# Whole-chunk transposed units, x loaded a second time, and three early pieces in the last pass

**Trace summary.** How to read it: one execution, slowest core, us unless ns; L and a number is a source line. 1 busy time by engine, 2 the same in 40 slices (tenths; PEclk the granted TensorE clock), 3 DMA queues, 4 the chain that set the end, 5 groups by cost and what they waited for, 6 DMA issues and landing times.

```text
span 627.2 us, 11002 instructions
## 1 busy us (share of the span) xinstructions
PE 585.5 (93%) x3484; PEld 256.3 (41%) x3485; DVE 347.2 (55%) x829; ACT 284.7 (45%) x699; POOL 275.5 (44%) x648
## 2 busy tenths in 40 slices
PE   5559999999999999999999999999999999999893
PEld 5224444444444444444444444434343233333231
DVE  3867899668777678776677776257750000000035
ACT  2556666667666666766657666221112200000011
POOL 0557997666666666666666666200000000003423
PEclk9799999999999999999999999999999999999998
DMA  8999999999999999999999996349999999999992
GB/s 309 422 416 414 417 416 416 416 417 416 417 417 417 419 417 417 418 416 418 419 416 417 418 417 253 134 150 423 420 424 419 423 420 423 420 424 419 423 419 103
DMA packets 41649, 244.58 MB, mean 390 GB/s; under 512 B 4624, under 2 KB 5008, under 8 KB 18448
## 3 DMA queue, kind: packets, MB, share of 16 engines
q1 hardware_dynamic: 41616, 244.20, 95.0%
HBM read 242.87 MB, written 1.31 MB: 389 GB/s over the span
## 4 chain that ended last, share of the span: by engine, by line
PE 50%; DMA 46%; DVE 2%; SPq 1%; ACT 1%; issue 1%; DVEq 0%
DMA scratch<-in_adj_rows 41%; PE acc L803 24%; PE acc L743 10%; PE bank_a L714 7%; PE bank_v L714 5%; DMA ring<-in_adj 4%; PE bank_y L688 1%; PE bank_v L844 1%; PE acc L852 1%; DVE matrices_sb L619 1%; PE bank_v L681 1%; ACT e_ht L522 0%; DVE matrices_sb L623 0%; SPq L308 0%; DVE xrow L667 0%
## 5 line engine op out<-in xcount | busy, mean ns | idle before, releaser
L406 POOL COPY scratch<-scratch 32x256 f32<-32x256 f32 x600 | 239.4, 399 | 142.5 <-PE bank_a L714 50.1
L466 ACT COPY scratch<-scratch 32x256 f32<-32x256 f32 x600 | 241.4, 402 | 76.6 <-PE bank_v L714 30.7
L743 PE MATMUL acc<-ring,y_sb 128*64 128x512 f32 x800 | 202.3, 595 | 0.4 <-ACT y_sb L479 0.4
L803 PE MATMUL acc<-ring,scratch 128*64 128x512 f32 x784 | 173.2, 595 | 4.1 <-DMA ring<-in_adj 3.5
L591 DVE STREAM_TRANSPOSE scratch<-ring 128x1024 f32<-128x1024 f32 x100 | 124.4, 1245 | 86.7 <-ACT scratch L466 52.6
L599 DVE COPY scratch<-scratch 32x256 f32<-32x256 f32 x400 | 166.1, 415 | 6.8 <-PE bank_a L714 1.3
L714 PE MATMUL bank_v<-scratch,e_ht 128*64 128x256 f32 x800 | 106.7, 391 | 13.1 <-DMA scratch<-in_adj_rows 11.1
L714 PE MATMUL bank_a<-scratch,e_ht 128*64 128x256 f32 x800 | 106.1, 386 | 4.8 <-DMA scratch<-in_adj_rows 3.3
L803 PEld LDWEIGHTS acc<-ring,scratch 128*64 128x64 f32 x784 | 54.8, 137 | 115.5 <-issue 106.6
L714 PEld LDWEIGHTS bank_v<-scratch,e_ht 128*64 128x64 f32 x800 | 54.8, 139 | 86.3 <-DMA scratch<-in_adj_rows 40.7
L714 PEld LDWEIGHTS bank_a<-scratch,e_ht 128*64 128x64 f32 x800 | 54.3, 138 | 80.2 <-DMA scratch<-in_adj_rows 35.8
(11 more groups left out here) (73 smaller groups left out, 192.0 us busy)
## 6 DMA issues: line engine op xcount, KB each, us to landing
ring<-in_adj SPq DMA_DIRECT2D x178, 1024.0 KB, 15.6
scratch<-in_adj_rows SPq DMA_DIRECT2D x100, 512.0 KB, 13.7
scratch<-in_adj SPq DMA_DIRECT2D x2, 1024.0 KB, 5.9
xrow<-in_x SPq DMA_DIRECT2D x1, 1280.0 KB, 5.6
out_rows<-xrow SPq DMA_DIRECT2D x5, 256.0 KB, 2.0
columns_sb<-in_columns SPq DMA_DIRECT2D x1, 181.5 KB, 5.5
matrices_sb<-in_matrices SPq DMA_DIRECT2D x1, 128.0 KB, 5.4
lines_sb<-in_lines SPq DMA_DIRECT2D x1, 66.5 KB, 7.0
```

Source lines behind the costliest of these rows:

```text
L406: last = nc.gpsimd.tensor_copy(quadrant_column(made_pair(n), r, q), quadrant_column(blocks_of(n), q, r))
L466: last = nc.scalar.copy(quadrant_column(made_pair(n), r, q), quadrant_column(blocks_of(n), q, r))
L743: last = pe.matmul(acc[h * D:(h + 1) * D, c, :], y_sb[:, f * D:(f + 1) * D], piece(u, c, f, h), start=False, stop=False, skip_group_check= ...
L803: last = pe.matmul(acc[h * D:(h + 1) * D, c, :], weights[:, f * D:(f + 1) * D], early_piece(c, f, h) if early else piece(u, c, f, h), star ...
```

**Old kernel.**

| | before |
|---|---|
| time, median of 3 | 629.01 us |
| the profiled execution: time, span | 628.95 us, 627.2 us |
| TensorE matmul busy | 585.5 us (93%) |
| VectorE, ScalarE, GpSimd busy | 347.2, 284.7, 275.5 us |
| HBM read | 242.87 MB, 389 GB/s over the span |
| chain that ended last | PE 50%, DMA 46%, DVE 2% |

**Reference program.**

```python
# layer 0
u = par_u[0] * par_u[1] * (diag_u[:, None] * x[:2048] @ W_u) + x[:2048]
i = par_i[0] * par_i[1] * (diag_i[:, None] * x[2048:] @ W_i) + x[2048:]
e = concatenate([u, i])
h = adj @ (adj.T @ e)
x = layernorm(x + layernorm(h) * ln_gamma + ln_beta + x)
# layer 1
XB = x @ B.T
u_comm = adj @ XB - sum(adj, axis=1, keepdims=True) * XB
x = layernorm(x + tanh(concatenate([x, t]) @ W1 + b1) @ W2 + b2 + u_comm)
```

**Modification.**

- Made units are whole chunks (128x2048), three of five (chunks 0, 2, 4), where before they were five half-chunk pairs (128x1024). The loaded pairs are four per panel, not five. The quadrant copies are 32x512, not 32x256: 48 per panel instead of 80.
- The buffers for this take the place of `xrow`, `zeros`, `matrices_sb` and the staging tile. At the start `x` and the matrices lie in the ring's last slot; `x` is loaded again at the end of pass 1, and GpSimd's `2x + beta` is computed then, not during pass 1.
- The order of the loads at the start: rows of panel 0 between its pieces.
- The last pass: three pieces of the last panel are loaded early, not two; `XB` is read where it lies, without copies to a staging tile, and its loop is unrolled.

```diff
-MADE = [(0, 0), (0, 2), (2, 0), (2, 2), (4, 0)]
-LOADED = [(c, t) for c in range(CHUNKS) for t in (0, 2) if (c, t) not in MADE]
+UNIT = PIECE
+MADE = [0, 2, 4]
+LOADED = [(c, t) for c in range(CHUNKS) for t in (0, 2) if c not in MADE]
-TAKEN = [("loaded", 0), ("made", 0), ("loaded", 1), ("made", 1), ("loaded", 2),
-         ("made", 2), ("loaded", 3), ("made", 3), ("loaded", 4), ("made", 4)]
+TAKEN = [("loaded", 0, 0), ("made", 0, 0), ("made", 0, 2), ("loaded", 1, 0), ("made", 1, 0),
+         ("made", 1, 2), ("loaded", 2, 0), ("loaded", 3, 0), ("made", 2, 0), ("made", 2, 2)]
-EARLY = 2
+EARLY = 3
...
-            sp.dma_start(xrow[:, :], x).then_inc(x_loaded, 16)
+            sp.dma_start(x_front, x).then_inc(x_loaded, 16)
...
-                        for c in ahead[m:m + 1]:
+                        for c in ahead[m:m + 1] if m < LOADS - 1 else ahead[m:]:
                             load_piece(k + (u + 1) // SLOTS, (u + 1) % SLOTS, c)
+            for c in PIECE_ORDER[:MADES]:
+                load_piece(0, 0, c)
+                load_rows(0, 0, PIECE_ORDER.index(c))
+            for m in range(MADES, LOADS):
+                load_rows(0, 0, m)
+            for c in PIECE_ORDER[MADES:]:
+                load_piece(0, 0, c)
             for c in PIECE_ORDER:
-                load_piece(0, 0, c)
-            round_of_loads(0)
+                load_piece(0, 1, c)
+            round_of_loads(0, first=1)
...
+            sp.wait_ge(rows_used, PANELS * LOADS)
             sp.wait_ge(pool_placed, PANELS * MADES)
+            sp.dma_start(xrow, x).then_inc(x_again, 16)
...
-            with pool.Fori(1, CHUNKS - 1) as k:
-                for slot in range(SLOTS):
-                    pool.wait_ge(third_done, k * (SLOTS * CHUNKS) + (slot + 1) * CHUNKS)
-                    pool.wait_ge(xb_copied, k + 3)
-                    nc.gpsimd.tensor_copy(xb_stage[...], xb[...]).then_inc(xb_staged, 1)
+            pool.wait_ge(x_again, 16)
+            for n, c in enumerate(CHUNK_ORDER):
+                nc.gpsimd.tensor_tensor(chunk(xrow, c), chunk(xrow, c), chunk(xrow, c), ALU.add)
+                nc.gpsimd.tensor_tensor(rows(chunk(xrow, c)), rows(chunk(xrow, c)), beta..., ALU.add)
...
-                nc.vector.transpose(blocks_of(n), panel_pair(u, *MADE[v])).then_inc(blocks_turned, 1)
+                nc.vector.transpose(blocks_of(n), panel_unit(u, MADE[v])).then_inc(blocks_turned, 1)
...
-            with pe.Fori(1, CHUNKS - 2) as k:
-                for u in range(SLOTS):
-                    third_of_panel(k, u, staged(k, u))
+            for k in range(1, CHUNKS - 1):
+                for u in range(SLOTS if k < CHUNKS - 2 else SLOTS - 2):
+                    third_of_panel(k, u, xb_of(k, u))
```

More of the change, by code:

```diff
@@ L87 @@
 BLOCKS_BEFORE_Y = 3
-EARLY = 2
-RESIDUAL_FROM = 2 * MADES
+EARLY = 3
 def gnn_kernel(nc, adj, adj_rows, x, matrices, columns, lines, out):
@@ L106, in gnn_kernel @@
         ring = sb("ring", [P, SLOTS * PANEL])
-        xrow = sb("xrow", [P, CHUNKS * BANK])
         e_ht = sb("e_ht", [P, CHUNKS * BANK])
-        scratch = sb("scratch", [P, (BUFFERS + 2 * MADE_BUFFERS) * PAIR])
+        scratch = sb("scratch", [P, BUFFERS * PAIR + 2 * MADE_BUFFERS * UNIT])
         rowsum = sb("rowsum", [P, GROUPS * HALVES])
@@ L123, in gnn_kernel @@
         y_sb = sb("y_sb", [P, HALVES * D])
-        zeros = sb("zeros", [P, BANK], BF16)
-        matrices_sb = sb("matrices_sb", [P, 2 * P])
         acc = ctx.enter_context(nc.psum_tensor("acc", [P, CHUNKS, BANK], F32))
@@ L143, in early_piece, with panel_unit @@
             return tiles[:, :, h * HALVES + f, :]
-        def panel_pair(slot, c, t):
-            at = slot * PANEL + c * PIECE + t * GROUP
-            return ring[:, at:at + PAIR]
+        def panel_unit(slot, c):
+            at = slot * PANEL + c * PIECE
+            return ring[:, at:at + UNIT]
+        front_at = (SLOTS - 1) * PANEL
+        xt = ring[:, front_at:front_at + CHUNKS * BANK]
+        x_front = ring[:, front_at + CHUNKS * BANK:front_at + 2 * CHUNKS * BANK]
+        matrices_sb = ring[:, front_at + 2 * CHUNKS * BANK:front_at + 2 * CHUNKS * BANK + 2 * P]
         w_ui = matrices_sb[:, 0:P]
@@ L162, in gnn_kernel @@
         th = scratch[:, (CHUNKS + 1) * BANK:(CHUNKS + 2) * BANK]
-        xb_stage = scratch[:, (CHUNKS + 2) * BANK:(CHUNKS + 2) * BANK + SLOTS * HALVES * D]
-        early_at = (CHUNKS + 3) * BANK
+        xrow_at = (CHUNKS + 2) * BANK
+        xrow = scratch[:, xrow_at:xrow_at + CHUNKS * BANK]
+        early_at = xrow_at + CHUNKS * BANK
         def norm_part(n, first, width):
             at = (n % 2) * ROWS8 * 10 + first * ROWS8
-            return matrices_sb[:, at:at + width * ROWS8]
+            return yt_sb[:, at:at + width * ROWS8]
         def stats(n):
@@ L181, in inverse @@
             return norm_part(n, 9, 1)
-        xt = ring[:, 3 * PANEL:3 * PANEL + CHUNKS * BANK]
         def chunk(tile, c):
@@ L208, in blocks_of, with made_unit, quadrant_column @@
         def blocks_of(v):
[L210 to L220, removed]
+            at = BUFFERS * PAIR + (v % MADE_BUFFERS) * UNIT
+            return scratch[:, at:at + UNIT]
+        def made_unit(v):
+            at = BUFFERS * PAIR + (MADE_BUFFERS + v % MADE_BUFFERS) * UNIT
+            return scratch[:, at:at + UNIT]
+        def quadrant_column(unit, partitions, column):
+            blocks = unit.rearrange("p (g c s) -> p g c s", c=QUADS, s=QUAD)
             return blocks[partitions * QUAD:(partitions + 1) * QUAD, :, column, :]
@@ L244, in gnn_kernel @@
         x_loaded = sem("x_loaded")
+        x_again = sem("x_again")
         small_loaded = sem("small_loaded")
@@ L250, in gnn_kernel @@
         ident_ready = sem("ident_ready")
-        zeros_ready = sem("zeros_ready")
+        constants_ready = sem("constants_ready")
         scale_step = sem("scale_step")
@@ L282, in gnn_kernel @@
         xb_copied = sem("xb_copied")
-        xb_staged = sem("xb_staged")
         third_done = sem("third_done")
@@ L323, in load_piece, with round_of_loads @@
                                + ((slot - SLOTS) * CHUNKS + CHUNK_ORDER.index(c) + 1))
+                elif slot == SLOTS - 1:
+                    sp.wait_ge(e_ready, CHUNKS)
                 load(k * SLOTS + slot, slot, c)
-            def round_of_loads(k, last=False):
-                for u in range(SLOTS):
+            def round_of_loads(k, first=0, last=False):
+                for u in range(first, SLOTS):
                     ahead = [] if last and u == SLOTS - 1 else PIECE_ORDER
@@ L386, in _ @@
                                     stacked[:, D - 1:D].to_broadcast([P, D - 1]), ALU.subtract).then_inc(ident_ready, 1)
[L388 to L399, removed]
             for n in range(PANELS * MADES):
@@ L405, in _ @@
                 for q, r in POOL_BLOCKS:
-                    last = nc.gpsimd.tensor_copy(quadrant_column(made_pair(n), r, q),
+                    last = nc.gpsimd.tensor_copy(quadrant_column(made_unit(n), r, q),
                                                  quadrant_column(blocks_of(n), q, r))
                 last.then_inc(pool_placed, 1)
[L409 to L412, removed]
@@ L414, in _ @@
-            with pool.Fori(1, CHUNKS - 1) as k:
-                for slot in range(SLOTS):
-                    pool.wait_ge(third_done, k * (SLOTS * CHUNKS) + (slot + 1) * CHUNKS)
-                    pool.wait_ge(xb_copied, k + 3)
-                    nc.gpsimd.tensor_copy(
-                        xb_stage[:, slot * HALVES * D:(slot + 1) * HALVES * D],
-                        xb[:, bass.ds(k * BANK + slot * HALVES * D, HALVES * D)]).then_inc(xb_staged, 1)
+            pool.wait_ge(pool_placed, PANELS * MADES)
@@ new lines, in _ @@
+            pool.wait_ge(x_again, 16)
+            for n, c in enumerate(CHUNK_ORDER):
+                nc.gpsimd.tensor_tensor(chunk(xrow, c), chunk(xrow, c), chunk(xrow, c),
+                                        ALU.add).then_inc(x2_step, 1)
+                pool.wait_ge(x2_step, 2 * n + 1)
+                nc.gpsimd.tensor_tensor(rows(chunk(xrow, c)), rows(chunk(xrow, c)),
+                                        beta_sb[:, :].unsqueeze(1).to_broadcast([P, ROWS8, D]),
+                                        ALU.add).then_inc(x2_step, 1)
@@ L423, in _ @@
             pool.wait_ge(rowsum_ready, len(BATCHES))
             pool.wait_ge(x1_turned, len(BATCHES))
-            pool.wait_ge(xb_staged, SLOTS * (CHUNKS - 2))
-            for c in range(CHUNKS):
+            pool.wait_ge(xb_copied, len(BATCHES))
+            pool.wait_ge(third_done, SLOTS * CHUNKS)
+            for n, c in enumerate(CHUNK_ORDER):
+                product = chunk(xb, CHUNK_ORDER[0])
                 nc.gpsimd.tensor_tensor(
-                    rows(chunk(xb, c)), rows(chunk(xb, c)),
+                    rows(product), rows(chunk(xb, c)),
@@ L429, in _ @@
                     rowsum[:, c * ROWS8:(c + 1) * ROWS8].unsqueeze(2).to_broadcast([P, ROWS8, D]),
```

(46 more changed lines are left out.)

**Predicted.** The prediction took pass 1 to be bound by the DMA, with TensorE limiting after the change. It summed 629 - 17 (pass 1) - 4.5 (tail) to about 607.5 us and predicted 607 us, range 602 to 616.

**Effect.** Run time went down by 2.2%.

The kernel after takes 615.22 us (median of 4 runs, 614.08 to 615.31); the ratio to the kernel before is 0.9777, with a 95% interval of 0.9765 to 0.9789. That is 13.8 us off 629.01 us, where 22 were forecast.

A forecast was written before the change was run, and what follows sets the result against it.

The forecast's parts named there:

- Main cause: In pass 1, DMA-bound at 18.86 us a panel, one 0.52 MB pair less lets TensorE limit at 17.96 us.
- Made supply: In pass 1, VectorE's three double-width units a panel, estimated at 15.5 us, stay under 17.96 us, so supply holds.
- The strongest way to slower: In pass 1, wide copies and transposes cost fully double: 19.5 us a panel, about 636 us total; slower given 0.07.
- Pass 1's term: Nineteen panels of 17.96 us from near 41.8 us: 19 us gained at best, 17 counted for the small DMA margin.
- The norm between the passes: After pass 1, GpSimd's work on the reloaded x may cost the norm up to 1 us.
- The tail: End of the last pass: VectorE's third chunk leaves the path, last landing comes 2.5 us sooner; some 4.5 us gained.

**Why the prediction was right in its direction and too high in its gain.**

**Main cause, right.** In pass 1 of the kernel before the DMA set the pace: a panel took 18.86 us, the time of its 7.86 MB. One 512 KB pair less per panel let TensorE set it, at 17.96 us, as forecast from the last panel of the kernel before, which had no pieces to load beside it: the 18 panels after panel 1 average 17.96 us. The kernel before with that one pair left out, the loads closing up behind it, ended pass 1 at 386.3 us and took 613.1 us; the change ended pass 1 at 386.5 us and took 615.2; before, it was 402.3 and 629.0. So the saved load accounts for the gain, and the other parts together cost about 2 us.

**Made supply, right.** That three wide units per panel (whole chunks transposed on the chip) would keep up was forecast with 15.5 us of VectorE a panel; it was 14.9, since a copy of twice the width took 0.668 us against 0.415, 1.6 times. The strongest way to slower, a supply that falls behind, did not come: TensorE never paused between 48 and 380 us.

**Pass 1's term, 17 us, was 15.8.** The sum let nineteen panels of 17.96 us follow a start at 41.8 us, 19 us at best, and took 2 off in case the DMA didn't keep up. The DMA kept up. What failed is the first panel, panel 1, to which the sum gave the time of the others: it began at 41.94 us but took 21.33 us, 3.4 more; before it took 19.81 (43.06 to 62.87). From 41.8 to 48.5 us the granted clock was 0.50, that is 1.2 GHz, and 1.00 (2.4 GHz) after that. The panel's first five steps in the chain took 7.56 us (41.94 to 49.50) where those of panel 2 took 4.18 (63.27 to 67.45): that is the whole 3.4 us. Ahead of the fall, from 36.0 to 41.7 us at 1.00, TensorE had been busy for 1.91 of 5.70 us. In the kernel before the stretch at half was 3.3 us long, not 6.7. So the 2 us taken off for another reason hid much of this, and that 17 came near 15.8 was in part luck. Why the clock stayed at half for longer is open: in a variant with the same code up to there it did so for 3.3 us (42.9 to 46.2), and panel 1 took 19.81 us.

**The norm between the passes was forecast at up to 1 us and was left out of the sum; it cost 2.3.** GpSimd's 2x + beta moved from pass 1, where it was hidden, to the stretch in which VectorE's layer norm of the first chunk is the chain. Three VectorE operations of 0.30 us became 1.26, 1.02 and 1.02 us. With GpSimd held back there, and the DMA as it was, they fell back to 0.29 us and the stretch by 2.4 us. The step that failed is the size of this term: the prediction allowed for GpSimd's work, but did not price the VectorE operations on the chain that run beside it. The Trainium skill, page "SBUF — State Buffer", section "Who interferes with whom", says that a VectorE instruction with two SBUF inputs contends with a GpSimd instruction that reads SBUF, and that the later one waits for the earlier to finish. This trace agrees: the slowed operations read two SBUF operands and ended 0.14 to 0.15 us after the GpSimd operation, while the batch-norm statistics, with one input, kept their 0.35 us inside a GpSimd operation.

**The tail, 4.5 us, was 0.3.** The step read: a third early piece brings the last landing 2.5 us sooner, and takes the third chunk's VectorE work off the path. The landing came 2.0 us sooner (197.9 us after the start of the last pass, 200.0 in the kernel before), and two chunks of VectorE's work stand at the end of the chain where three had stood. Neither was worth what the sum gave it, because TensorE was the limit. The early pieces lay ready from the start of the last pass, but their products were done only between the pieces of the last panel but one. So when the first of these pieces lands, TensorE has ten products of 1 MB pieces and three transposes ahead of it with two early pieces or with three, and needs 19.5 us (583.54 to 603.07; in the kernel before 596.66 to 616.19). From the start of the last pass to the end of that work it took 202.6 us, before 202.3; from there to the end of the run 10.4 us, before 11.0. So the sooner landing brought nothing, and VectorE's third chunk 0.6 us, since most of it had run beside TensorE's last products. Two early pieces instead of three left the last pass at 213.1 us in both. With the same three pieces, but their products done after the first panel of the last round, the last products waited for the DMA again and the last pass took 210.9 us. The rows that warn of it were in the trace of before: the last products of the last pass ran back to back (32 instructions from 606.72 us) without a wait for a piece, and the very last began at 614.32 us, half a microsecond after the last landing (613.86), so that a sooner landing could have brought no more than that.

The three misses, 1.2 + 2.3 + 4.2 us, are the 7.7 us between the forecast sum of 21.5 us and the measured 13.8.

**What to carry to other kernels.**

When a stage is bound by its loads, the time of a unit in which the loads happen to be absent tells what the next limit will be, and one experiment that takes away bytes and nothing else can settle it. Prefetching more of the last tile brought nothing here until its work was also done ahead: count what the consumer still has to do once the last pieces start to land. Before work moves to an idle engine, look at which operations on the chain will run beside it, and price them as the trace shows them to run beside that engine.

**What the runs showed of the hardware that I had not expected.**

A GpSimd operation of 1.0 to 1.3 us holds up a VectorE operation of 0.29 us that starts inside it until 0.14 us after its end; the VectorE operation's recorded time grows (to 1.26 us) and shows no idle time before it, so in a profile it looks like a slow operation and not like a wait.

Panel 1, in code common to the change and three of the experiments on it, ended at 63.27, 62.24, 63.10 and 61.52 us in four profiles. Early in it the granted clock was 0.50 in all four, until 48.5, 46.8, 48.0 and 46.2 us: the later it rose, the later the panel ended. The spread, 1.8 us, goes into the total: differences of that size between single runs of these kernels need the marks within the run to be assigned.
